# Final combine of a mixture of experts: the two regions added on TensorE instead of VectorE, with the later steps further behind

**Profiler page.** One profiled execution on the slowest core, in us unless ns is written; L12 is line 12 of the kernel. 1 busy time (PEld: TensorE's weight loads), 2 busy tenths in 40 slices (PEclk: granted clock), 3 DMA queues, 4 the chain that ended last, 5 costly groups with the idle time before them and its releaser, 6 DMA issues. The chain is left out here.

```text
span 2224.3 us, 37254 instructions
## 1 busy us (share of the span) xinstructions
PE 1887.2 (85%) x11618; PEld 1556.4 (70%) x11618; DVE 1174.3 (53%) x3250; ACT 973.3 (44%) x1762; POOL 1197.6 (54%) x1046
## 2 busy tenths in 40 slices
PE   1578999999999997989999999985527999999940
PEld 1466777777777775668888888864416888989840
DVE  6775777777677774633333333325574333333348
ACT  0464666666666664722222222215513333434334
POOL 5464655666565520057777777703322666666644
PEclk9998999999999998999999999997958999999975
DMA  4487666666666631967777777716595888888868
GB/s 98 134 298 236 189 186 188 191 189 192 181 198 190 187 120 54 327 228 248 244 247 246 245 246 244 252 52 189 162 268 150 204 202 203 210 205 209 204 173 255
DMA packets 265753, 447.34 MB, mean 201 GB/s; under 512 B 36846, under 2 KB 170492, under 8 KB 265428
## 3 DMA queue, kind: packets, MB, share of 16 engines
q0 software_dynamic: 77184, 210.68, 37.3%
q1 hardware_dynamic: 188060, 231.29, 31.4%
q10 hardware_dynamic: 312, 2.92, 0.4%
HBM read 338.52 MB, written 112.68 MB: 203 GB/s over the span
## 5 line engine op out<-in xcount | busy, mean ns | idle before, releaser
L910 PE MATMUL sum_ps_b<-h,counts 128*128 128x512 f32 x1960 | 534.2, 409 | 0.0
L779 POOL DMA_INDIRECT edge_rows_b<-h_rows,edge_src x324 | 382.8, 1182 | 261.1 <-PE edge_sum_ps_b L797 222.9
L779 POOL DMA_INDIRECT edge_rows_p<-h_rows,edge_src x324 | 355.8, 1098 | 291.9 <-DMA h_rows<-h 148.7
L1426 PE MATMUL sum_ps_p<-h,wide 128*128 128x512 f32 x1960 | 497.8, 393 | 10.7 <-DVE wide L1340 10.7
L1426 PEld LDWEIGHTS sum_ps_p<-h,wide 128*128 128x128 f32 x1960 | 365.7, 189 | 86.1 <-DVE wide L1340 11.1
L910 PEld LDWEIGHTS sum_ps_b<-h,counts 128*128 128x128 f32 x1960 | 346.6, 190 | 59.0
L939 ACT ACTIVATE counts<-group_ps 128x784 fp32r<-128x784 f32 x320 | 264.5, 827 | 200.0 <-PE group_ps L900 198.4
L1950 POOL DMA_INDIRECT moe_sums<-ye,slot_target x114 | 181.6, 1593 | 94.7 <-DVE ye L2027 94.4
L853 DVE TENSOR_TENSOR lo_onehot<-iota,loT 128x1024 bf16<-128x1024 f16 x320 | 220.5, 689 | 0.0
L1987 PE MATMUL ye_ps<-ew,hidT 128*128 x912 | 215.6, 379 | 0.0
L900 PEld LDWEIGHTS group_ps<-key_onehot,lo_onehot 128*128 128x128 bf16 x2560 | 146.1, 117 | 85.6 <-issue 35.5
(11 more groups left out here) (289 smaller groups left out, 2709.4 us busy)
## 6 DMA issues: line engine op xcount, KB each, us to landing
expert_w<-in_L_ffn_w SPq DMA_DIRECT2D x114, 512.0 KB, 4.3
bytes_in<-counts SPq DMA_DIRECT2D x40, 784.0 KB, 7.0
counts<-count_bytes SPq DMA_DIRECT2D x280, 96.0 KB
h_rows<-h SPq DMA_DIRECT2D x48, 512.0 KB, 4.3
y_parts<-moe_sums SPq DMA_DIRECT2D x48, 256.0 KB, 3.3
ew<-in_L_ffn_w SPq DMA_DIRECT2D x4, 2048.0 KB, 18.6
moe_sums<-z_b POOLq DMA_DIRECT2D x1, 6784.0 KB, 23.9
z_t<-zt_b SPq DMA_DIRECT2D x49, 128.0 KB
```

What stands on the lines that cost most here:

```text
L779: pool.indirect_dma_start(out=g.rows[n % GROWS][:], out_offset=None, in_=m.hrows, in_offset=bass.IndirectOffsetOnAxis(ap=m.edge_src[:, k, ...
L910: last = pe.matmul(sum_ps[b % 2][:], counts[b % 2][:, h, :], m.h[:, h, :, :].rearrange("p a d -> p (a d)"), start=(h == 0), stop=(h == NT ...
L1426: last = pe.matmul(sum_ps[t % 2][:], counts[t % 2][:, h, :], m.h[:, h, :, :].rearrange("p a d -> p (a d)"), start=(h == 0), stop=(h == NT ...
```

**Timings so far.**

| what | value |
|---|---|
| time, median of 3 runs | 2227.42 us (2225.92 to 2228.17) |
| the profiled execution | 2226.09 us, span 2224.3 us |
| the combine: first load issued, last load issued, end of the span | 2149.9, 2210.0, 2224.3 us |
| 2175 to 2185 us: VectorE, ScalarE, GpSimd busy of 10 us | 9.95, 4.57, 4.66 |
| the same stretch: granted TensorE clock, DMA share, GB/s | 0.50, 0.96, 300 |
| VectorE's small operations: aggregate, reciprocal, shift | 174 ns (two a pair), 155 ns, 144 ns |
| 2135 to 2145 us (end of the expert stage): granted clock | 1.00 |
| 1696 to 1700, 1700 to 1704, 1704 to 1708 us (start of the expert stage): granted clock | 0.50, 0.75, 1.00 |
| 1684 to 1688 and 1688 to 1692 us (TensorE busy 1.71, then 0.00): granted clock | 1.00, 0.55 |

**Task.**

```python
moe = jnp.sum(topk_w[..., None] * sel, axis=2)      # two experts of each row
y = x + moe
mu = jnp.mean(y, axis=-1, keepdims=True)
var = jnp.var(y, axis=-1, keepdims=True)
y = (y - mu) / jnp.sqrt(var + EPS) * gamma + beta
x = x + y                                            # the x on the right is the row before the layer's own normalisation
```

**Patch.** TensorE adds the two parts: it multiplies each by the identity (float32) and accumulates both products in one of four PSUM buffers (y_sum). VectorE and ScalarE read the sum there. Mean and variance move from PSUM to four buffers in SBUF. The ring of loads and of results has five buffers instead of four. The reciprocal, the shift and the normalisation are now two pairs behind the statistics (one before), and the scaling by gamma four pairs (two before). SyncE's and GpSimd's programs are the same but for the ring's length; a load is now free to overwrite a buffer once TensorE has read it.

```diff
--- before.py
+++ after.py
@@ -2043,7 +2043,7 @@
 
 
 def combine_stage(nc, m, gamma, out):
-    RING = 4
+    RING, SUMS, MV = 5, 4, 4
     with ExitStack() as ctx:
         sem = m.sem
 
@@ -2052,9 +2052,9 @@
 
         gam = ctx.enter_context(nc.sbuf_tensor("gamma_sb", [P, D], F32))
         y, norm, scaled, res = sb("y_parts", [P, 2, 2, D], RING), [ctx.enter_context(nc.psum_tensor(f"y_norm{i}", [P, 2, D], F32)) for i in range(3)], sb("y_scaled", [P, 2, D], 2), sb("res", [P, 2, D], RING)
-        total = sb("y_sum", [P, 2, D], 3)
-        st, mv = sb("ln2_stats", [P, 2, 6], 2), [ctx.enter_context(nc.psum_tensor(f"ln2_mv{i}", [P, 2, 2], F32)) for i in range(3)]
-        root, rstd, shift = sb("ln2_root", [P, 2], 2), sb("ln2_rstd", [P, 2], 2), sb("ln2_shift", [P, 2], 2)
+        total = [ctx.enter_context(nc.psum_tensor(f"y_sum{i}", [P, 2, D], F32)) for i in range(SUMS)]
+        st, mv = sb("ln2_stats", [P, 2, 6], 2), sb("ln2_mv", [P, 2, 2], MV)
+        root, rstd, shift = (sb(n, [P, 2], 3) for n in ("ln2_root", "ln2_rstd", "ln2_shift"))
         s_gb, s_y = sem("gamma_in"), sem("y_ready")
         s_in, s_out = ([sem(f"{n}{i}") for i in range(RING)] for n in ("y_in", "out_stored"))
         s_st, s_mv, s_root, s_rstd, s_shift, s_norm, s_scaled, s_res = (sem(n) for n in (
@@ -2094,61 +2094,65 @@
 
             @block.vector
             def _(dve):
-                for r in range(3):
+                for r in range(MV):
                     dve.memset(mv[r][:], 1.0)
                 dve.wait_ge(s_gb, 16)
-                for b in range(NB + 2):
-                    a = b - 1
-                    if b < NB:
-                        n = tiles_of(b)
-                        dve.wait_ge(s_in[b % RING], 32 * (b // RING + 1))
-                        wait(dve, s_norm, b - 2)
-                        dve.tensor_tensor(total[b % 3][:, 0:n, :], y[b % RING][:, 0, 0:n, :], y[b % RING][:, 1, 0:n, :], ALU.add).then_inc(s_y, 1)
-                    if b >= 2:
-                        n = tiles_of(b - 2)
-                        dve.wait_ge(s_norm, b - 1)
-                        wait(dve, s_res, b - 3)
-                        dve.tensor_tensor(scaled[b % 2][:, 0:n, :], norm[(b - 2) % 3][:, 0:n, :], gam[:].unsqueeze(1).to_broadcast([P, n, D]),
+                for b in range(NB + 4):
+                    a = b - 2
+                    if 0 <= a < NB:
+                        dve.wait_ge(s_root, a + 1)
+                        wait(dve, s_norm, a - 2)
+                        dve.reciprocal(rstd[a % 3][:], root[a % 3][:]).then_inc(s_rstd, 1)
+                    if b >= 4:
+                        c = b - 4
+                        n = tiles_of(c)
+                        dve.wait_ge(s_norm, c + 1)
+                        wait(dve, s_res, c - 1)
+                        dve.tensor_tensor(scaled[c % 2][:, 0:n, :], norm[c % 3][:, 0:n, :], gam[:].unsqueeze(1).to_broadcast([P, n, D]),
                                           ALU.mult).then_inc(s_scaled, 1)
                     if 0 <= a < NB:
-                        dve.wait_ge(s_root, a + 1)
-                        wait(dve, s_norm, a - 1)
-                        dve.reciprocal(rstd[a % 2][:], root[a % 2][:]).then_inc(s_rstd, 1)
+                        dve.wait_ge(s_rstd, a + 1)
+                        dve.scalar_tensor_tensor(out=shift[a % 3][:], in0=mv[a % MV][:, :, 0], scalar=-1.0, in1=rstd[a % 3][:],
+                                                 op0=ALU.mult, op1=ALU.mult).then_inc(s_shift, 1)
                     if b < NB:
                         dve.wait_ge(s_y, b + 1)
                         wait(dve, s_mv, b - 1)
                         for t in range(tiles_of(b)):
-                            last = dve.bn_stats(st[b % 2][:, t, :], total[b % 3][:, t, :])
+                            last = dve.bn_stats(st[b % 2][:, t, :], total[b % SUMS][:, t, :])
                         last.then_inc(s_st, 1)
-                    if 0 <= a < NB:
-                        dve.wait_ge(s_rstd, a + 1)
-                        dve.scalar_tensor_tensor(out=shift[a % 2][:], in0=mv[a % 3][:, :, 0], scalar=-1.0, in1=rstd[a % 2][:],
-                                                 op0=ALU.mult, op1=ALU.mult).then_inc(s_shift, 1)
-                    if b < NB:
                         dve.wait_ge(s_st, b + 1)
-                        wait(dve, s_shift, b - 2)
-                        wait(dve, s_root, b - 2)
+                        wait(dve, s_shift, b - MV + 1)
+                        wait(dve, s_root, b - MV + 1)
                         for t in range(tiles_of(b)):
-                            last = dve.bn_aggr(mv[b % 3][:, t, :], st[b % 2][:, t, :])
+                            last = dve.bn_aggr(mv[b % MV][:, t, :], st[b % 2][:, t, :])
                         last.then_inc(s_mv, 1)
+
+            @block.tensor
+            def _(pe):
+                for b in range(NB):
+                    n = tiles_of(b)
+                    pe.wait_ge(s_in[b % RING], 32 * (b // RING + 1))
+                    wait(pe, s_norm, b - SUMS + 1)
+                    for k in range(2):
+                        last = pe.matmul(total[b % SUMS][:, 0:n, :].rearrange("p t d -> p (t d)"), m.ident[:],
+                                         y[b % RING][:, k, 0:n, :].rearrange("p t d -> p (t d)"), start=(k == 0), stop=(k == 1))
+                    last.then_inc(s_y, 1)
 
             @block.scalar
             def _(act):
-                for b in range(NB + 1):
-                    if b >= 1:
-                        a = b - 1
+                for b in range(NB + 2):
+                    if b < NB:
+                        act.wait_ge(s_mv, b + 1)
+                        wait(act, s_rstd, b - 2)
+                        act.activation(root[b % 3][:], mv[b % MV][:, :, 1], ACT.Sqrt, bias=m.eps[:, 0:1]).then_inc(s_root, 1)
+                    if b >= 2:
+                        a = b - 2
                         act.wait_ge(s_shift, a + 1)
                         wait(act, s_scaled, a - 2)
                         for t in range(tiles_of(a)):
-                            last = act.activation(norm[a % 3][:, t, :], total[a % 3][:, t, :], ACT.Identity, bias=shift[a % 2][:, t:t + 1],
-                                                  scale=rstd[a % 2][:, t:t + 1])
+                            last = act.activation(norm[a % 3][:, t, :], total[a % SUMS][:, t, :], ACT.Identity, bias=shift[a % 3][:, t:t + 1],
+                                                  scale=rstd[a % 3][:, t:t + 1])
                         last.then_inc(s_norm, 1)
-                    if b < NB:
-                        act.wait_ge(s_mv, b + 1)
-                        wait(act, s_rstd, b - 1)
-                        act.activation(root[b % 2][:], mv[b % 3][:, :, 1], ACT.Sqrt, bias=m.eps[:, 0:1]).then_inc(s_root, 1)
-
-
 
 
 def program(nc, x, src, dst, w0, b0, g0, bt0, w1, b1, g1, bt1, gate_w, gate_b, ew1, eb1, ew2, eb2, gamma, beta, out):
```

**Forecast.** The store-ordered load loop was taken to bound the combine: 9.4 us per three pairs, six loops 56 us, last load near 2224 instead of 2210, drain about 1 us longer: +15, 2242, plus one for half clock: 2243 us, range 2231 to 2257.

**Outcome.** Run time went up by 0.66%.

The changed kernel takes 2241.51 us (median of 4 runs, 2240.44 to 2242.23) against 2226.67 us: ratio 1.0066, 95% interval [1.0048, 1.0083]. It is 0.66% slower, about 15 us. The profiled execution has a span of 2239.0 us against 2224.3 us.

A forecast was written before the change was run, and what follows sets the result against it.

The forecast's parts named there:

- VectorE needs about 2.0 us a pair without the addition.: VectorE in the combine: statistics 0.73, scaling 0.69 and small operations 0.55 us, against 2.59 us a pair with the addition.
- The loop of the kernel before: 6.8 us and the hand-offs, against 7.8.: Load queue before the change: addition through store to landed load, three pairs, 6.8 us plus hand-offs, against 3 x 2.59.
- A loop of three pairs, 9.4 us.: Load queue after the change: landing, sum, statistics, scaling, GpSimd, store; 3.13 us a pair, or 11.2 us at half clock.
- Load 6 near 2167.5, the last near 2224, the drain a microsecond longer.: Combine's loads: six loops, 56 us, from load 6 to load 24; last load near 2224 instead of 2210.
- +15 us: Whole kernel: predicted loss from the later last load and the longer drain, giving 2242 us before the half-clock allowance.
- DMA bandwidth is not the limit.: DMA engines in the combine: claimed to be less busy after the change than before, so bandwidth does not bind.
- A microsecond for stretches at half clock.: TensorE's clock in the combine: one us added for half-clock stretches, taking the forecast from 2242 to 2243 us.
- The way to a faster kernel, 2213 us at VectorE's 2.0 us a pair.: Rival in the combine: loads land in near 2 us, sums run ahead, VectorE sets the pace; chance of faster 0.08.

**Why the prediction was right.**

The changed kernel took 2241.5 us against 2226.7 before; 2243 us was predicted, in a range of 2231 to 2257. The mechanism was right. That the number came within 1.5 us is in part luck, as said below.

**The main cause.** Of the 15 us, the combine accounts for 12.3 in the two profiled executions (89.4 us against 77.1 from its first load to the end). They are lost because each load is issued behind the store of an earlier pair, and the scaling that this store needs now runs four pairs behind the statistics instead of two, while the ring grew only from four buffers to five. Load, landing, sum, statistics, scaling, GpSimd's addition, store and next load form a loop over three pairs that takes 9.11 us, 3.04 us a pair, against 2.59 us before. The kernel before had a loop of three pairs too, of about 7.3 us (an estimate from its trace), shorter than three of VectorE's rounds.

With only SyncE's order changed, so that each load stands behind a store three pairs older, the kernel took 2221.0 us beside 2228.9 for the kernel before (ratio 0.9973); with eight load buffers instead of five 2221.5 us (0.9972). With the lags put back to one and two pairs, and TensorE still adding, it took 2218.7 us beside 2225.7 (0.9969). With the new lags and the addition on VectorE it took 2243.2 us beside 2225.7 (1.0078). So the lags together with the store-ordered loads cost the time. The addition on TensorE alone does not, but its 1.98 us, where VectorE's addition took 0.98, is one term of the loop of 9.11 us.

**"VectorE needs about 2.0 us a pair without the addition."** The sum is right, 0.76 + 0.25 + 0.13 + 0.67 + 0.15 = 1.96 us by the trace after, but it is not the length of a round, as the operations overlap: with SyncE's order changed, rounds in which nothing held VectorE up took 1.72 us. This did not touch the forecast, as VectorE did not set the pace; it was idle nearly half of the time.

**"The loop of the kernel before: 6.8 us and the hand-offs, against 7.8."** The addition went in with 0.69 us. That is the time of the few that ran clear of GpSimd's addition; most took 0.97 us. The trace gives about 7.3 us for the whole, so the loop was shorter than the round, as said.

**"A loop of three pairs, 9.4 us."** Right in structure and near in size: 9.11 us in the steady part. Landing from the first issue took 3.6 us (3.8 was said), TensorE 1.98 us (1.8 was said, worked out from narrower products), the statistics 0.76, GpSimd 1.26. The turn at the lower clock took 10.55 us (11.2 was said).

**"Load 6 near 2167.5, the last near 2224, the drain a microsecond longer."** 2166.5 and 2224.3 us; from the last load to the end 14.7 us instead of 14.3. The six turns from load 6 to load 24 took 57.2 us (2166.5 to 2223.7, from the first record of one load to that of the other) where 56 was said. Here luck helped. The prediction reckoned from the kernel before, whose first load was taken to come at 2149.9 us; it was issued at 2147.2. The changed kernel's was issued at 2149.6, 2.4 us later, by the scatter of the earlier stages. So "+15 us" for the combine was 12.3, and the last load came at 2224.3 only with those 2.4 us. With 12.3 us on the median before the time would be 2239.0, still within the range.

**"DMA bandwidth is not the limit."** Right, though the kernel before showed a DMA share of 0.96 at 300 GB/s, which looks like a full queue. With each load behind an older store the same engines carried 378 GB/s, at a share of 1.08.

**"A microsecond for stretches at half clock."** The clock was 1.00 from about 2158 us on but for one stretch (0.96, then 0.61, from 2166 to 2174 us), where TensorE had waited for a load. The turn in it took 1.4 us more than a steady one, so the correction was near in size.

**The way to a faster kernel, 2213 us at VectorE's 2.0 us a pair.** It supposed that loads land in near 2 us once fewer compete. They landed in 3.2 us (median; 3.3 before), and in 4.5 and 4.6 us in the two kernels with the loop loosened. Even where loads no longer held it up, the kernel ran at 2.2 us a pair with the lags of the change: a pair's sum waits until a normalisation has freed one of four sum buffers, and ScalarE takes the root of the pair two ahead before it. That is a second loop (sum, statistics, root, normalisation) over two pairs, 4.40 us. The prediction had not seen this one.

**What stays open.** No run loosened the loads of the kernel before alone; its trace shows one wait for a load, of 0.43 us, in the steady part, and the rest of its limit is VectorE's busy time. How much of the loss would go with a sum of half the length is open too: with only one of the two products TensorE's clock stayed at 0.50, one product took 2.08 us, and the kernel took 2240.1 us beside 2228.9, as slow as with both.

**What to carry to other kernels.**

When a pipeline stage is moved further behind, follow the buffer that it frees to the queue that refills it: if loads are issued in program order behind stores, each pair of added lag takes one pair out of the prefetch, whatever the ring says. Count the loop in pairs and in microseconds; here 9.1 us over three pairs, 3.04 us a pair, was longer than the old round of 2.59. Leave room in the count, as loads landed in 4.5 us instead of 3.2 once they ran freely: over five pairs that is an estimate of 10.4 us, 2.1 us a pair, close to the 2.15 us measured with the old lags. A freed engine is worth nothing until that loop is shorter than its new round. Changing the issue order, more load buffers, or the old lags each turned a loss of 0.66% into a gain of about 0.3%. And compare a stage from its own first instruction: earlier stages moved the start of this one by up to 8 us from trace to trace.

**What the runs showed of the hardware.**

A tiny operation of VectorE can stand still for the whole of an operation of GpSimd. With the lags put back to one and two pairs and the reciprocal moved behind the scaling, the shift (128x2, mean and reciprocal both read from SBUF) started just behind GpSimd's addition, took 1.25 us instead of 0.15, and ended with it; VectorE's round was 3.11 us, and the kernel took 2242.7 us. With the same lags and the reciprocal ahead of the scaling, so that the shift started ahead of GpSimd's addition, the kernel took 2218.7 us (on another chip, ratios 1.0078 and 0.9969). In the kernel before, where the mean lay in PSUM, the shift took 0.14 us in the middle of GpSimd's addition (2186.84 us, for 1.26), and the statistics, with one input, were not held behind it either (2186.75 us, for 0.73). But VectorE's addition of the two parts, both in SBUF, took 0.97 us where it started before the end of GpSimd's addition:

```profile
2187.40 0.14 DVE L2125 SCALAR_TENSOR_TENSOR ln_shift<-ln_mv,ln_rstd 128x2 f32<-128x2 f32 x1
...
2187.68 0.97 DVE L2106 TENSOR_TENSOR y_sum<-y_parts 128x512 f32<-128x512 f32 x1
```

It took 0.69 us at 2190.80, when GpSimd had ended. The Trainium skill, "GPSIMD Engine Reference", section "Specifications", lists contention with VectorE instructions that have two inputs in SBUF; the trace agrees. The changed kernel moved the mean to SBUF, and its shift still took 0.15 us: it starts right behind the scaling, 0.16 us ahead of GpSimd's addition.

TensorE doing half the work was not quicker: one float32 product of 512 columns a pair took 2.08 us at a granted clock of 0.50, two took 1.98 us at 1.00.
